# Flamingo-gated two-layer block on 8 cores: the expert weights loaded ahead of the relative-position bias table, and the table in eight pieces

### Which function is being tuned?

```python
x = x + jnp.tanh(g_xattn[0]) * _L0_xattn_ref(_layernorm(x, axis=-1), ctx_1024, ctx_1024)
x = x + jnp.tanh(g_ffn[0]) * _L0_ffn_ref(_layernorm(x, axis=-1), L0_ffn_weight, L0_ffn_weight_scale, L0_ffn_bias)
x = x + jnp.tanh(g_xattn[1]) * _L1_xattn_ref(_layernorm(x, axis=-1), ctx_1024, L1_xattn_wq, L1_xattn_wk, L1_xattn_wv, L1_xattn_wo, L1_xattn_rel_bias)
x = x + jnp.tanh(g_ffn[1]) * _L1_ffn_ref(_layernorm(x, axis=-1), L1_ffn_wg, L1_ffn_w1, L1_ffn_w3)
```

```python
bias = compute_bias(rel_bias, T, S)
scores = jnp.einsum('bhtd,bhsd->bhts', q, k) + bias
...
h1 = jnp.einsum('bsi,eio->beso', x, w1)
h3 = jnp.einsum('bsi,eio->beso', x, w3)
ev = jax.nn.silu(h1) * h3
return jnp.einsum('bse,besd->bsd', gates, ev)
```

### What was edited?

w1 and w3 are issued behind wg, before SP's wait for dist. The table is read in NP = 8 pieces of two heads, each with its own semaphore, table0 to table7; AHEAD = NP makes the condition u >= AHEAD never true, so all eight are issued at once. W of unit u waits for table{u}.

```diff
+AHEAD = NP
...
-    ldwg=16, ldw1=16, ldw3=16, distw=16, table0=16, table1=16, table2=16, table3=16, outw=16 * NT, warm=1, blank=5, filled=5, ident=6,
+    ldwg=16, ldw1=16, ldw3=16, distw=16, outw=16 * NT, warm=1, blank=5, filled=5, ident=6,
+    **{f"table{u}": 16 for u in range(NP)},
...
             load(wg_s[:, :], wg, "ldwg")
+            load(w1_s[:, :, :], w1.rearrange("e i o -> i e o"), "ldw1")
+            load(w3_s[:, :, :], w3.rearrange("e i o -> i e o"), "ldw3")
             sp.wait_ge(*done("dist"))
             load(dist_d, dist[:, :], "distw")
             sp.wait_ge(sems["distw"], TOTAL["distw"])
-            for g in range(NG):
-                spread = bass.AP(dist_d.tensor, HG * g * 2 * S, [[1, P], [2 * S, HG], [1, W]])
-                load(ebias[:, HG * g:HG * (g + 1), :], spread, f"table{g}")
-            load(w1_s[:, :, :], w1.rearrange("e i o -> i e o"), "ldw1")
-            load(w3_s[:, :, :], w3.rearrange("e i o -> i e o"), "ldw3")
+            for u in range(NP):
+                if u >= AHEAD:
+                    sp.wait_ge(sems[f"table{u - AHEAD}"], TOTAL["table0"])
+                spread = bass.AP(dist_d.tensor, 2 * u * 2 * S, [[1, P], [2 * S, 2], [1, W]])
+                load(ebias[:, 2 * u:2 * u + 2, :], spread, f"table{u}")
...
-                    pool.wait_ge(sems[f"table{u // 2}"], TOTAL["table0"])
+                    pool.wait_ge(sems[f"table{u}"], TOTAL["table0"])
...
-                    dve.wait_ge(sems[f"table{u // 2}"], TOTAL["table0"])
+                    dve.wait_ge(sems[f"table{u}"], TOTAL["table0"])
```

### What did one profiled run look like?

The page is one execution under the profiler, slowest core; times in us unless marked ns, Lnnn a source line. Parts: engine busy times, 40 slices in busy tenths (PEclk is TensorE's granted clock), DMA queues, the critical chain, the costliest instruction groups (busy, mean ns, idle before and its releaser), DMA issues.

```text
span 69.1 us, 2021 instructions; the slowest of 8 cores (67.4 to 69.1 us)
## 1 busy us (share of the span) xinstructions
PE 59.9 (87%) x647; PEld 39.4 (57%) x647; DVE 56.2 (81%) x174; ACT 48.5 (70%) x116; POOL 38.2 (55%) x79
## 2 busy tenths in 40 slices
PE   1999859999999979968778999998499999999950
PEld 0347637856584665645464768675383656577740
DVE  4889999999988996889999999979038798979620
ACT  0994959999688983399949859868266734998500
POOL 6976229784698490423609469989967510440000
PEclk9999999999999999999999999999999999999999
DMA  0572320000000107969999999930000000000101
GB/s 0 152 174 28 74 43 0 9 0 0 0 0 14 24 0 132 148 141 266 207 207 242 222 216 288 266 107 11 0 9 0 0 0 0 0 14 0 38 0 38
DMA packets 6762, 5.30 MB, mean 77 GB/s; under 512 B 1072, under 2 KB 6704, under 8 KB 6752
## 3 DMA queue, kind: packets, MB, share of 16 engines
q1 hardware_dynamic: 6464, 5.04, 33.6%
q10 hardware_dynamic: 288, 0.13, 0.7%
HBM read 5.01 MB, written 0.16 MB: 75 GB/s over the span
## 4 chain that ended last, share of the span: by engine, by line
PE 61%; DVE 22%; issue 7%; ACT 4%; POOL 2%; DVEq 0%; ACTq 0%
PE pO L989 9%; PE pE L970 6%; PE pO L1103 6%; PE pS L947 5%; DVE qx L736 3%; PE pC L1088 3%; PE pS L1088 3%; PE pS L945 3%; PE pC L1094 2%; PE pE L1094 2%; PE pC L957 2%; ACT kS L401 2%; PE pC L998 2%; PE pS L937 2%; PE pC L918 2%
## 5 line engine op out<-in xcount | busy, mean ns | idle before, releaser
L736 DVE TENSOR_REDUCE qx<-pS 128x2 bf16<-128x512 f32 (+1 forms) x28 | 18.7, 689 | 1.1 <-PE pS L947 0.4
L475 ACT ACTIVATE probs<-pE 128x512 f32<-128x512 f32 x23 | 13.0, 594 | 3.6 <-PE pE L970 3.2
L570 POOL TENSOR_TENSOR probs<-probs,ebias 128x512 f32<-128x512 f32 x11 | 13.7, 1271 | 1.8 <-ACT probs L475 1.8
L989 PE MATMUL pO<-probs,vals 128*9 128x128 f32 x224 | 8.9, 274 | 1.1 <-issue 1.1
L970 PE MATMUL pE<-qB,kS 128*128 128x128 bf16 x96 | 8.6, 219 | 0.1
L970 PEld LDWEIGHTS pE<-qB,kS 128*128 128x128 bf16 x96 | 6.3, 98 | 2.3 <-ACT probs L475 1.1
L564 POOL TENSOR_SCALAR_AFFINE_SELECT probs<-probs 128x256 f32<-128x256 f32 (+1 forms) x12 | 5.8, 493 | 3.2 <-ACT probs L475 3.0
L989 PEld LDWEIGHTS pO<-probs,vals 128*9 128x9 f32 x224 | 4.7, 89 | 4.0 <-issue 3.2
L947 PE MATMUL pS<-kS,qA 128*128 128x256 bf16 x32 | 5.9, 271 | 0.4 <-DVE qx L736 0.2
L401 ACT ACTIVATE diag<-idf,gk 128x128 f32<-128x128 f32 x16 | 4.9, 388 | 1.2 <-DVE gk L777 1.2
L1103 PEld LDWEIGHTS pO<-ev,diag 128*128 128x128 f32 x32 | 4.1, 191 | 1.7 <-issue 1.2
(11 more groups left out here) (197 smaller groups left out, 145.3 us busy)
## 6 DMA issues: line engine op xcount, KB each, us to landing
ebias<-bias_by_distance SPq DMA_DIRECT2D x4, 768.0 KB, 12.8
w_s<-w SPq DMA_DIRECT2D x2, 512.0 KB, 18.7
ctxn<-ctx_n ACTq DMA_DIRECT2D x2, 64.0 KB, 2.9
x_s<-x SPq DMA_DIRECT2D x2, 64.0 KB, 2.7
ctxt<-ctx_t SPq DMA_DIRECT2D x1, 128.0 KB, 3.0
out<-y SPq DMA_DIRECT2D x2, 64.0 KB, 1.6
wk_s<-wk SPq DMA_DIRECT2D x1, 64.0 KB, 2.7
wv_s<-wv SPq DMA_DIRECT2D x1, 64.0 KB, 3.1
```

Of the source, the lines that this page charges most:

```text
L475: nc.scalar.activation(dst, bank("G", *at_)[:, :], ACT.Exp, scale=1.0 if layer else SCALE).then_inc(sems[counter(*item)], 1)
L570: signal(pool.tensor_tensor(probs[1, c][:, u], probs[1, c][:, u], bias_of(c, u), ALU.mult), *item)
L736: signal(v.tensor_reduce(dst, bank("F", layer, c, u)[:, :].rearrange("p (n k) -> p n k", n=len(hs)), AX.X, ALU.max, negate=True), "M", lay ...
L989: last = mm(psum["O", 0][32 * j:32 * j + DH + 1, g * P:(g + 1) * P], vals[layer][:, kb, HG * g + j, :], src, start=(kb == 0), stop=(kb == ...
```

### How fast was the old version?

| | us |
|---|---|
| runs shown, median (lowest, highest) | 71.97 (70.88, 73.08), 2 runs |
| the profiled execution's own time | 70.87 |
| its span, slowest core (core 1) | 69.1 |
| spans of the 8 cores | 67.4 to 69.1 |
| busy on core 1: PE, DVE, ACT, POOL | 59.9, 56.2, 48.5, 38.2 |
| moved by DMA on core 1 | 5.30 MB |

### Faster or slower?

The kernel now needs 1.2% less time.

The changed kernel takes 69.82 us (median of 11 runs, 69.74 to 70.01) against 70.89 us before (10 runs, 70.31 to 73.08), 1.07 us less; the ratio is 0.9875, 95% interval 0.9845 to 0.9905: 1.25% faster, less than the 2% from which a change counts as one. The ratios leave out runs over 1.5% above the fastest of the same kernel, and of a kernel that stalls these are the executions with the longest stalls, so a ratio can show less than the medians do. What the kernel before loses now and then (73.08) is not seen any more: the runs of after lie within 0.3 us.

A forecast was written before the change was run, and what follows sets the result against it. Core 1, the slowest, was taken to lose 1.12 us at 48.12 to late PE code held behind expert weights. Span 69.1 - 1.1 = 68.0, plus 1.77 around it, gives 69.8 us; own range 69.2 to 70.4, 8 in 10: 69.2 to 71.6.

The forecast's parts named there:

- The term of -1.1 us: First values matmuls of query tile 1, layer 1, at 48.12 on core 1: the 1.12 us wait for code goes.
- Got through only as the last expert weights drained: Queue q8, core 1, about 46.75: PE's 16 KB code block passed only as w1 and w3 drained; PE stood 1.12 us.
- the step at 8.12: One DVE instruction at 8.12 takes 0.85 us on core 1, 0.29 on core 5; ahead of everything the change moves.
- The block "at 42 to 44": Sign of being right: the q8 code block that stood at 46.75 us stands at 42 to 44 in the changed kernel.
- The rival's remark that long table rows may let code through where short rows don't: Rival that the stall at 48 us stays, 70.9 us, chance 0.15; a block passed amid long rows at 34 us.
- Both ... will be in before 15: w1 and w3, issued from about 7.8 us, move between about 9.5 and 14.7 us and land before 15.
- the slack of some 8 us: Code block between 12.1 and 13.8 us: one block lasts PE some 8 us, so a hold of 1 or 4 is hidden.
- Eight pieces at 0: Table issue on SP from 24.62: eight issues take 4.1 to 14.2 us, hidden; finer semaphores gain 0.
- about 2 us apart: Sign of being right: table pieces land about 2 us apart from 29 to 43 us, and no product waits.
- The early step (70.4): Rival: weights moving at 9.5 to 14.7 us beside DVE and PE work bring a new 0.57 us step; chance 0.12.
- the slower table (72.4): Rival: four further issues each bring a hole of about 1 us; GpSimd's products and values matmuls move 2.6 us; chance 0.08.
- The rival of 69.2: Rival: the long DVE instruction at 8.12 is also missed on all cores, slowest span 67.4 us; chance 0.05.

The follow-up runs named there:

- a foreign trail: Changed kernel with extra loads, unused by the computation, behind the eight pieces: 70.28 and 70.40 us (1 MB short rows), 70.38 (2 MB short), 72.67 and 76.05 (long).
- the two trails of 2 MB: Changed kernel with extra data loaded behind the eight pieces: 2 MB in rows of 512 bytes, 70.38 us; 1.97 MB in rows of 1,536 bytes, 76.05 us.
- the trails of long rows: Changed kernel with table heads loaded again behind the eight pieces, in rows of 1,536 bytes: 0.98 MB, 72.67 us; 1.97 MB, 76.05 us.
- the second copy: Changed kernel with w1 and w3 loaded once more (1 MB, rows of 512 bytes) behind the eight pieces, the real ones early: 70.28 us, again 70.40 us.
- the 2 MB trail: Changed kernel with w1 and w3 loaded again twice (2 MB, rows of 512 bytes) behind the eight pieces, into ev and diag: 70.38 us.
- with one wait: Changed kernel in which GpSimd's k0low.1 also waits for DVE's qhi.0.1: 69.38 us, again 69.36 us against 69.90 for the changed kernel.

### Why the prediction came out as it did

- **The time**: 69.8 forecast, 69.82 measured; the profiled execution 69.72, with 68.0 us of span. The term of -1.1 us is the issue piece of 1.12 us, and it is gone.
- **The cause, a block of PE's code held by what follows the table**: shown from both sides. The move alone takes the stall away, w1 and w3 put back bring it back, and a foreign trail brings it back too.
- **"Got through only as the last expert weights drained"**: this step failed in its form. The forecast did not hang on it, since with nothing behind the table either form lets the block through at 42. In the two trails of 2 MB the block passed with 1.12 and 0.55 MB still to come. What the runs show instead: since 42.5 (41.95 on cores without the step at 8.12, later by as much as a core's DVE was late at 8.12), the hour of the undisturbed block, at most 1.13 MB of q1 went ahead of it, on any core of any run, some 70 KB for each of 16 engines. In the kernel before, the weights that followed the table were 1.05 MB, nearly as much as that bound, so draining and being let past nearly fell together in its trace. Two rows had told them apart all the same: on core 0 some 0.05 MB still moved, for 1.0 us, after the block, and the block at 34.24 on core 1 passed with 2.7 MB of the table and the weights still to come. The prediction put the second down to long rows, which the trails of long rows refute. The Trainium skill (DMA: Bandwidth & Descriptors, Queues, rings and completion order) has the engines take turns between queues; the trace agrees that the block need not wait for the end, but behind a backlog the turn came only after 0.2 to 1.13 MB, on 36 cores too late for PE, by 0.2 to 4.4 us. What sets the turn stays open.
- **The block "at 42 to 44"**: it came at 41.9 to 42.6, the early edge. The prediction had it wait for the table's end at 43.4; but the table itself ends earlier when nothing is queued behind it (42.3 at the latest on core 4), and then the block goes by PE's own progress: it starts at 41.95 on the cores without the step at 8.12 and at 42.5 on those with it.
- **The rival's remark that long table rows may let code through where short rows don't**: wrong, and the other way round. One megabyte behind the pieces held the block to 47.0 at most in short rows (46.4 where it was the second copy) and to 48.0 in long ones; the long rows moved at 169 GB/s on core 7, the short ones of the 2 MB trail at 319 on core 2. That row length made the rate is not shown, as the sources differ too.
- **"Both ... will be in before 15"**: missed on all cores but one. The later of the two landed at 14.8 to 16.6, because the 1.05 MB ran at 160 GB/s and not at the 200 to 300 that I took from the end of the table. It cost nothing: the first wanted block of code then came at 13.5 to 15.9 instead of 13.0 to 13.6, inside the slack of some 8 us that the prediction had given it, and the weights are wanted at 50.8.
- **Eight pieces at 0**: right. Their issue took 5.28 us of SP (4.1 to 14.2 forecast), no product waited, and the kernel with four quarters is as fast. But "about 2 us apart" was wrong: on core 4 the pieces land at 32.0, 33.0, 35.9, 37.4, 39.2, 40.3, 41.3 and 42.3, between 1.0 and 2.9 us apart.
- **The early step (70.4) and the slower table (72.4)** did not come. The rival of 69.2 did not come by itself either, as four cores kept the step at 8.12; with one wait it can be had (69.36).
- **Faster by 2% or not**: 1.25% by the comparison, inside "within 2%", the likeliest of the three. The chances for this were added up wrongly: half of the forecast's 0.60 and the last case's 0.05 make 0.35 for "faster by over 2%", not 0.32, and leave 0.57, not 0.60, for "within 2%".

### What carries over to other kernels?

An issue piece in the middle of a group of matmuls whose data were ready is code that came late: look for the 16 KB block of the instruction queue, and ask how much data stood in the queue when it was due. Large loads that are wanted late belong where the DMA is silent, or behind a wait that keeps the queue empty at that hour; here either was worth 1 us and cost nothing. And a stall seen beside a draining queue does not show that it lasts until the drain: only a longer queue tells that.

### What the hardware did that I had not expected

- A block of code was let past a backlog after a bounded amount of data, at most 1.13 MB in these runs, but after no bounded time: 3.4 us for 1.08 MB of short rows, 7.7 us for 1.12 MB of long ones.
- The stalls come in steps: 0.30, 0.57, 0.84, 1.12, 1.39, 1.94, 2.22, 2.49, 4.13 and 4.41 us are all within 0.03 of a multiple of 0.276 (0.75 and, twice, 0.20 are not). No run shows why.
- A stall of 1.94 us or more cost more than its length, since the granted clock fell to 0.50 behind it (for 2.6 us at least behind that of 2.22); behind those of 1.39 and less it stayed at 1.00.
- DVE's product at 8.12 (up to 8.57 on some cores) took 0.84 to 0.85 us instead of 0.28 or 0.29 on all 57 cores of the kept traces on which GpSimd's started 0.040 to 0.047 us behind it, and on none of the 40 with 0.050 us or more. At 0.048 and 0.049 us it went either way, 8 cores with the long one and 7 without, and on these 7 GpSimd's took 0.52 us instead of 0.43. So one of the two gives way; what settles which is not shown. It is shown for the one pair of instructions only.
